# A selective scan with an expert layer: new places for the projection steps, ScalarE's parts and the loads of a batch

### What does this kernel compute?

```python
def reference(x, x_proj_w, dt_proj_w, dt_proj_b, A_log, D_param, gate_w, gate_b, expert_w, expert_b):
    xn = _layernorm(x)                                    # x: (16, 512, 512)
    x_dbl = einsum('bld,kd->blk', xn, x_proj_w)           # 128 + 16 + 16 columns
    delta_un, Bm, Cm = x_dbl[..., :128], x_dbl[..., 128:144], x_dbl[..., 144:]
    delta = softplus(einsum('blr,dr->bld', delta_un, dt_proj_w) + dt_proj_b)
    A = -exp(A_log)                                       # (512, 16)
    # along the sequence, for each of 512 channels and 16 states:
    #   state = exp(delta * A) * state + delta * Bm * xn ;  y = sum over states of state * Cm
    s = y + xn * D_param
    top_idx = top_k(xn @ gate_w + gate_b, 2)              # 8 experts, 2 for each token
    all_out = relu(xn @ expert_w + expert_b)
    g = silu(mean of the 2 chosen rows of all_out)
    return x + s * g
```

### Which lines change?

The steps of the projections get new unit numbers: from 20 on most stand one or two units later, `NS` one later, `NZ0` two earlier. ScalarE's copies, Softplus parts and delta copies get tables of their own in place of fixed lags; the lags between a step and its copy are now 5 to 7 units. A tile's Relu stands 6 units behind the tile, or 7 for tiles at units 16 to 34, in place of 7. `FRONT`, `XD_AT`, `COPY_Y_AT` and `SIG_AT` move by one or two units at some places; the tiles themselves stay where they were, and so do the first batch's own places for steps. On the SyncE queue the next batch's first two weight loads go behind most of the B and C rows, and an `xo` load and a store go to the next batch's start.

```diff
 QUAD = 4
-STEPS = {0: "Z1", 9: "Z2", 16: "NT0", 18: "NT1", 20: "NT2", 22: "NT3", 24: "NX0", 26: "NX1", 28: "Z3",
-         35: "NK", 41: "NR", 42: "NS", 48: "NZ0"}
+STEPS = {0: "Z1", 9: "Z2", 16: "NT0", 18: "NT1", 20: "NT2", 23: "NT3", 25: "NX0", 27: "NX1", 30: "Z3",
+         37: "NK", 41: "NR", 43: "NS", 46: "NZ0"}
 FIRST_STEPS = {0: "Z1", 9: "Z2", 21: "NT0", 23: "NT1", 25: "NT2", 27: "NT3", 29: "NX0", 31: "NX1", 33: "Z3",
                40: "NK", 45: "NR", 46: "NS", 50: "NZ0"}
...
 ORDER = list(STEPS.values())
-COPY_LAG = 6
-DELTA_LAG = 10
-DVE_LAG = 7
-FRONT = {"stats": (2, 3, 4, 5), "var": 5, "root": 8, "apply": (11, 13, 13, 15), "gate": 32, "rank": 38}
+COPY_AT = {6: "Z1", 15: "Z2", 22: "NT0", 24: "NT1", 25: "NT2", 28: "NT3", 31: "NX0", 34: "NX1", 37: "Z3",
+           46: "NR", 48: "NS", 51: "NZ0"}
+FIRST_COPY_AT = {6: "Z1", 15: "Z2", 27: "NT0", 29: "NT1", 31: "NT2", 33: "NT3", 35: "NX0", 37: "NX1", 39: "Z3",
+                 51: "NR", 52: "NS", 56: "NZ0"}
+DELTA_AT = {10: "Z1", 19: "Z2", 41: "Z3", 55: "NZ0"}
+FIRST_DELTA_AT = {10: "Z1", 19: "Z2", 43: "Z3", 60: "NZ0"}
+FRONT = {"stats": (2, 3, 4, 5), "var": 5, "root": 8, "apply": (11, 13, 13, 15), "gate": 34, "rank": 40}
 FIRST_FRONT = {"stats": (11, 11, 12, 12), "var": 13, "root": 16, "apply": (19, 19, 20, 20), "gate": 37, "rank": 44}
-XD_AT = {62: 0, 7: 1, 31: 2, 46: 3}
+XD_AT = {62: 0, 7: 1, 32: 2, 47: 3}
 XD_ADD_AT = 1
 POOL_C = (2, 2, 1, 0)
 TILES = 15
-TILE_AT = {8 + (i * 36) // 10: i for i in range(TILES)}
+TILE_AT = {j: i for i, j in enumerate((8, 11, 15, 18, 22, 26, 29, 33, 36, 40, 44, 47, 51, 54, 58))}
 FIRST_TILE_AT = {14 + (i * 34) // 10: i for i in range(TILES)}
 LAST_TILE_AT = {5 + (i * 34) // 10: i for i in range(TILES)}
 TURN_LEAD = 4
 EVAC_LAG = 1
-RELU_LAG = 7
+RELU_LAG = 6
+BUSY_UNITS = range(16, 35)
 LOAD_LAG = EVAC_LAG
-STORE_LAG = RELU_LAG + 1
+STORE_LAG = 1
 ROWS_AT = (61, 63)
-COPY_Y_AT = {24: 0, 41: 1, 56: 2, 8: 3}
-SIG_AT = ((27, 28, 29), (43, 44, 45), (57, 58, 59), (9, 11, 12))
+SEND_AT = (11, 11)
+COPY_Y_AT = {26: 0, 41: 1, 57: 2, 8: 3}
+SIG_AT = ((28, 29, 30), (43, 44, 45), (58, 59, 60), (9, 11, 12))
 LAST_SIG_AT = ((27, 28, 29), (43, 44, 45), (47, 48, 49), (51, 53, 54))
 FIRST_AT = {3: (0, 1), 4: (2,), 6: (3,)}
...
         def tiles_at(b):
             return FIRST_TILE_AT if is_first(b) else LAST_TILE_AT if is_last(b) else TILE_AT
-        def tiles_before(b):
-            return {} if is_first(b) else FIRST_TILE_AT if is_second(b) else TILE_AT
+        def relus_at(b):
+            return {j + RELU_LAG + (j in BUSY_UNITS): i for j, i in tiles_at(b).items()}
+        def relus_before(b):
+            return {} if is_first(b) else relus_at(b - 1)
+        def copies_at(b):
+            return FIRST_COPY_AT if is_first(b) else COPY_AT
+        def deltas_at(b):
+            return FIRST_DELTA_AT if is_first(b) else DELTA_AT
         def sig_at(b):
             return LAST_SIG_AT if is_last(b) else SIG_AT
...
                             store_out(b - 2, 3)
                     if b > 0 and i == 6:
                         load_xo(b - 1, 1)
-                    if i == 13 and nxt:
-                        next_c(b, 1)
-                        if b < B - 2:
-                            load_x(b + 2)
                     if i + 2 < TILES:
                         load_w(b, i + 2)
-                    elif nxt:
-                        load_w(b + 1, i + 2 - TILES)
                     if b > 0:
+                        if i == 0:
+                            if b > 1:
+                                load_xo(b - 2, 3)
+                                store_out(b - 2, 2)
                         if i == 7:
                             store_out(b - 1, 0)
                         if i == 9:
...
                             if not nxt:
                                 load_xo(b - 1, 3)
                     if nxt:
+                        if i == SEND_AT[b > 0]:
+                            send_bc(b + 1)
                         if i == 11:
-                            send_bc(b + 1)
                             sp.wait_ge(bc_out, (b + 2) * 16)
                             next_b(b, 0)
                         if i == 12:
                             next_b(b, 1)
                             next_c(b, 0)
-                            if b > 0:
-                                load_xo(b - 1, 3)
                         if i == 13:
+                            next_c(b, 1)
+                            if b < B - 2:
+                                load_x(b + 2)
                             next_b(b, 2)
                         if i == 14:
                             next_c(b, 2)
                             next_b(b, 3)
-                            if b > 0:
-                                store_out(b - 1, 2)
                             next_cp(b, 0)
+                            load_w(b + 1, 0)
                             next_c(b, 3)
                             next_cp(b, 1)
+                            load_w(b + 1, 1)
                             next_cp(b, 2)
                     elif i == 13:
                         store_out(b - 1, 2)
...
             def batch(b, par, pair):
                 nxt = not is_last(b)
-                steps, front, sig = steps_at(b), front_at(b), sig_at(b)
-                tiles, before = tiles_at(b), tiles_before(b)
+                front, sig = front_at(b), sig_at(b)
+                tiles, relus, before = tiles_at(b), relus_at(b), relus_before(b)
+                copies, deltas = copies_at(b), deltas_at(b)
                 for j in range(UNITS):
                     if j - LOAD_LAG in tiles and tiles[j - LOAD_LAG] + 2 < TILES:
                         load_rows(b, par, tiles[j - LOAD_LAG] + 2)
                     if j in ROWS_AT and nxt:
                         load_rows(b + 1, 1 - par, ROWS_AT.index(j))
-                    if j - STORE_LAG in tiles:
-                        store_rows(b, par, tiles[j - STORE_LAG])
+                    if j - STORE_LAG in relus:
+                        store_rows(b, par, relus[j - STORE_LAG])
                     if j - STORE_LAG + UNITS in before:
                         store_rows(b - 1, 1 - par, before[j - STORE_LAG + UNITS])
                     if j == front["root"] and nxt:
...
                     for tt in range(TT):
                         if j == front["apply"][tt] and nxt:
                             ln_apply(b + 1, tt)
-                    name = steps.get(j - COPY_LAG)
+                    name = copies.get(j)
                     if name and (nxt or name[0] != "N"):
                         no = step_no(b, name)
                         if name[:2] == "NT":
...
                         elif name == "NS":
                             copy_bc(b + 1, no)
                     for part in range(3):
-                        name = steps.get(j - COPY_LAG - part)
+                        name = copies.get(j - part)
                         if name == "NZ0" and nxt:
                             softplus(b + 1, 0, step_no(b, name), part)
                         elif name and name[0] == "Z":
                             softplus(b, int(name[1]), step_no(b, name), part)
-                    name = steps.get(j - DELTA_LAG)
+                    name = deltas.get(j)
                     if name == "NZ0" and nxt:
                         keep_delta(b + 1, 0)
                     elif name and name[0] == "Z":
...
                         times_d(b + 1, 1 - par, 0)
                     if j - EVAC_LAG in tiles:
                         keep_turned(b, par, tiles[j - EVAC_LAG])
-                    if j - RELU_LAG in tiles:
-                        tile_relu(b, par, pair, tiles[j - RELU_LAG])
-                    if j - RELU_LAG + UNITS in before:
-                        tile_relu(b - 1, 1 - par, pair if par else pair - 1, before[j - RELU_LAG + UNITS])
+                    if j in relus:
+                        tile_relu(b, par, pair, relus[j])
+                    if j + UNITS in before:
+                        tile_relu(b - 1, 1 - par, pair if par else pair - 1, before[j + UNITS])
                     if j in COPY_Y_AT:
                         if COPY_Y_AT[j] < DT - 1:
                             copy_y(b, par, COPY_Y_AT[j])
...
             def batch(b, par, pair):
                 nxt = not is_last(b)
-                steps, front, sig = steps_at(b), front_at(b), sig_at(b)
+                copies, front, sig = copies_at(b), front_at(b), sig_at(b)
                 for j in range(UNITS):
                     scan(b, j)
...
                             gate(b + 1)
                         if j == front["rank"]:
                             rank(b + 1, 1 - par)
-                    name = steps.get(j - DVE_LAG)
+                    name = copies.get(j - 1)
                     if name and name[0] == "Z":
                         delta_u(b, par, int(name[1]))
                     if name == "NZ0" and nxt:
```

### Where does the old version spend its time?

The page is one execution under the profiler, slowest core; times in us unless marked ns, Lnnn a source line. Parts: engine busy times, 40 slices in busy tenths (PEclk is TensorE's granted clock), DMA queues, the critical chain, the costliest instruction groups (busy, mean ns, idle before and its releaser), DMA issues.

```text
span 2199.4 us, 30159 instructions
## 1 busy us (share of the span) xinstructions
PE 1817.0 (83%) x8688; PEld 1184.4 (54%) x8688; DVE 1963.0 (89%) x3114; ACT 1372.0 (62%) x2370; POOL 1863.7 (85%) x1004
## 2 busy tenths in 40 slices
PE   4597887979889788887979879797897979879895
PEld 2364655646556455554646546464564646546553
DVE  4688899898999989899898999989899898998997
ACT  3456667575666666666566666656666666675664
POOL 2867998888889888998888988888898988988896
PEclk8699999999999999999999999999999999999997
DMA  6769799798978989798797997989799897997995
GB/s 226 290 220 367 229 334 312 252 345 249 346 272 277 338 248 360 244 309 320 246 368 234 328 302 258 339 254 357 247 295 347 251 357 229 320 323 238 375 293 153
DMA packets 279350, 640.76 MB, mean 291 GB/s; under 512 B 22272, under 2 KB 22784, under 8 KB 268944
## 3 DMA queue, kind: packets, MB, share of 16 engines
q1 hardware_dynamic: 185776, 446.36, 58.3%
q10 hardware_dynamic: 68832, 125.34, 15.8%
q0 software_dynamic: 24576, 67.13, 11.0%
HBM read 516.58 MB, written 122.16 MB: 290 GB/s over the span
## 4 chain that ended last, share of the span: by engine, by line
PE 34%; DVE 25%; issue 15%; ACT 10%; POOL 9%; DMA 5%; ACTq 1%; SPq 0%; DVEq 0%; POOLq 0%
PE z_ps L1094 17%; DVE scan_ps L935 9%; DVE p_sb L945 5%; POOL dbx L495 5%; PE y_ps L1110 4%; PE proj_ps L1044 4%; DVE h_sb L935 3%; ACT scan_ps L645 3%; PE y_ps L1127 3%; PE xt_ps L1079 2%; POOL pp_sb L506 2%; DVE stats L796 2%; POOL xs_rows L517 2%; DMA xn<-in_x 1%; PE proj_ps L1036 1%
## 5 line engine op out<-in xcount | busy, mean ns | idle before, releaser
L495 POOL TENSOR_TENSOR dbx<-b_sb,u_sb 128x1024 f32<-128x1024 f32 x512 | 1240.7, 2557 | 118.8 <-DMA b_sb<-bc_rows 49.1
L1094 PE MATMUL z_ps<-w_sb,xsT 128*128 128x512 f32 x1920 | 913.4, 621 | 88.0 <-ACT r_sb L666 83.0
L935 DVE TENSOR_TENSOR_SCAN scan_ps<-scan_ps,dbx 128x512 f32<-128x512 f32 x704 | 847.6, 1220 | 83.7 <-ACT scan_ps L645 62.8
L645 ACT ACTIVATE scan_ps<-delta,a_sb 128x512 f32<-128x512 f32 x1024 | 700.7, 689 | 349.0 <-DVE p_sb L945 293.1
L1094 PEld LDWEIGHTS z_ps<-w_sb,xsT 128*128 128x128 f32 x1920 | 363.9, 200 | 474.6 <-issue 460.1
L1110 PE MATMUL y_ps<-ident,p_sb 128*128 128x128 f32 x2816 | 419.9, 283 | 172.3 <-DVE p_sb L945 171.9
L506 POOL TENSOR_TENSOR pp_sb<-h_sb,c_sb 128x1024 f32<-128x1024 f32 (+1 forms) x192 | 412.8, 2150 | 140.0 <-PE y_ps L1127 68.5
L1110 PEld LDWEIGHTS y_ps<-ident,p_sb 128*128 128x128 f32 x2816 | 333.7, 144 | 314.9 <-DVE p_sb L945 218.1
L945 DVE TENSOR_TENSOR p_sb<-scan_ps,c_sb 128x512 f32<-128x512 f32 x704 | 472.6, 671 | 29.2 <-PE y_ps L1110 29.2
L935 DVE TENSOR_TENSOR_SCAN h_sb<-scan_ps,dbx 128x512 f32<-128x512 f32 x320 | 387.9, 1212 | 51.5 <-ACT scan_ps L645 50.9
L660 ACT ACTIVATE xsT<-xt_ps 128x512 f32<-128x512 f32 x240 | 141.7, 590 | 93.8 <-issue 54.5
(11 more groups left out here) (114 smaller groups left out, 1346.8 us busy)
## 6 DMA issues: line engine op xcount, KB each, us to landing
w_sb<-in_ew SPq DMA_DIRECT2D x240, 1024.0 KB, 7.9
b_sb<-bc_rows SPq DMA_DIRECT2D x64, 1024.0 KB, 13.7
ys_rows<-r_sb ACTq DMA_DIRECT2D x240, 256.0 KB, 6.6
xs<-xs_rows ACTq DMA_DIRECT2D x238, 256.0 KB, 6.2
c_sb<-bc_rows SPq DMA_DIRECT2D x64, 512.0 KB, 15.3
xn<-in_x SPq DMA_DIRECT2D x16, 1024.0 KB, 15.9
c_sb<-bc_rows SPq DMA_DIRECT2D x16, 1024.0 KB, 18.0
xo<-in_x SPq DMA_DIRECT2D x64, 256.0 KB, 8.0
```

Source lines behind the costliest of these rows:

```text
L495: nc.gpsimd.tensor_tensor(dbx[:, k % DBX_PAIRS], b_sb[:, 2 * m:2 * m + 2, :], u_sb[:, dt % 2, :].unsqueeze(1).to_broadcast([P, 2, T]), ALU ...
L645: nc.scalar.activation(scan_ps[:, bank_of(j), :], delta[:, dt % 2, :], ACT.Exp, scale=a_sb[:, dt, n:n + 1]).then_inc(da_ready, 1)
L935: nc.vector.tensor_tensor_scan(state, bank, dbx[:, j // 2 % DBX_PAIRS, r % 2, :], 0.0, ALU.mult, ALU.add).then_inc(scanned, 1)
L1094: nc.tensor.matmul(z_ps[:], xsT[:, slot, c, :], w_sb[:, i % WRING, c, :], start=(c == 0), stop=False)
```

### How fast was the old version?

| | |
|---|---|
| time, median of 3 runs (lowest to highest) | 2204.69 us (2202.8 to 2206.23) |
| the profiled execution's own time; its span | 2201.18 us; 2199.4 us |
| VectorE (DVE) busy | 1963.0 us, 89% |
| GpSimd (POOL) busy | 1863.7 us, 85% |
| TensorE matmul (PE) busy | 1817.0 us, 83% |
| ScalarE (ACT) busy | 1372.0 us, 62% |
| DMA, mean rate | 291 GB/s |
| chain that ended last, by engine | PE 34%, DVE 25%, issue 15%, ACT 10%, POOL 9%, DMA 5% |
| PE's matmuls of the expert tiles (L1094) | 913.4 us busy; 83.0 us idle before them, for ScalarE's Relu (L666) |
| granted TensorE clock, mean | 0.947 |

### Did it help?

The kernel now needs 1.5% less time.

The kernel after the change takes 2169.55 us (median of 4 runs, 2166.68 to 2175.2), beside 2205.46 us (2202.8 to 2208.9) before. The ratio is 0.9853, with a 95% interval of 0.9834 to 0.9872: faster by 1.5%, 36 us. The prediction was 2158 us, with a range of 2118 to 2198 us.

The account below looks back on a forecast made before the run. The prediction took VectorE to set the pace, held up by ScalarE's late exponentials behind copies waiting for TensorE. It summed 2204.7 - 57 + 10 to about 2158 us, range 2118 to 2198 us.

Parts of the forecast that it names:

- VectorE sets the pace and loses its time behind ScalarE, which waits for TensorE at its copies: VectorE busy 1963 of 2199 us; ScalarE held 71.9 us at token copies, 32.5 us at B and C rows.
- A tile between the two token projections helps: On TensorE: with the spread steps and later copies, it should remove most of 71.9 us and part of 32.5 us.
- Half of the 113.7 us that VectorE waits for exponentials is won, 57 us: VectorE's scans waiting for ScalarE's exponentials, 62.8 + 50.9 us: half was claimed as gain, 57 us.
- Give back 10 us, in part for Relus placed a unit earlier: Loss of 10 us for earlier Relus outside the busy stretch and for TensorE, whose work there stays the same.
- Rows ahead of weights: nothing: B and C rows loaded before weights help GpSimd; VectorE waits only 20.8 us for it, so no gain counted.
- The strongest way to be slower: TensorE is full whatever the order, and the idle time only moves: In the projection stretch, later copies hold the bank and next tiles are pushed: about 2215 us; chance of slower 0.14.

### Why was the prediction right in sign and range, and where it failed?

The change made the kernel 36 us faster (2205.46 to 2169.55 us, ratio 0.9853); 47 us were forecast. The main cause is that ScalarE and TensorE, which work in order and hand results to each other through single PSUM banks, now come to these hand-overs with less waiting on both sides: ScalarE waits 32.4 us at the token copies in place of 71.9, TensorE 28.5 us for the Relu in place of 83.0. VectorE, which sets the pace, waits 22.8 us less for ScalarE's exponentials, 23.1 us less for TensorE to free a product slot and 14.7 us less for GpSimd; 12.1 us at the ranking and 17.7 us in the gate's one-hot writes (eight small VectorE writes a batch) were given back.

It takes the new steps, the placed copies and the new Relus together. With copies back at a fixed six units behind their steps the kernel takes 2196.96 us, 27 us of the 36 lost; the Relus' old places cost 27 us too (2205.19 beside 2178.38 us, both with the old load order); the new Relus alone make the kernel before slower, 2213.09 us. These parts don't add up: the Relus are worth their 27 us only with the new places there, and the copies' places were not tried without the rest. Of the 27 us for the Relus, 5.6 us lay ahead of the first scan in the profiled executions, where nothing was changed; a regular batch differs by 1.71 us (133.17 beside 131.46).

- *VectorE sets the pace and loses its time behind ScalarE, which waits for TensorE at its copies.* This held. ScalarE's waits at the token copies fell from 71.9 to 32.4 us, at the copy of the B and C rows from 32.5 to 1.7 us. But the exponentials are not the only way from there to VectorE: with the copies at fixed lags it waits as little for exponentials (89.0 us beside 90.9) and loses at what it needs of TensorE, 18.6 us more at the ranking and 8.9 us more at the product slot.
- *A tile between the two token projections helps.* This held, and more strongly than thought. With the second projection ahead of the tile and the bank freed in time, the changed kernel takes 2267.81 us. This is the worth of the tile among the change's other places, not what its absence cost the kernel before, where the copies stood elsewhere; and of the 98 us over the whole change 45.5 us lie in the one-hot writes, which GpSimd holds.
- *Half of the 113.7 us that VectorE waits for exponentials is won, 57 us.* This term was mis-sized: the wait fell to 90.9 us, by 22.8 us. As much came from a wait that the sum left out, VectorE's for a free product slot, which fell by 23.1 us, from 29.2 to 6.1 us. The new places did that, and not the Relus: with new places alone the wait is 6.1 us, though TensorE still waits 107.3 us for Relus, and with new Relus alone it is 30.0 us, though TensorE waits only 11.6 us for them.
- *Give back 10 us, in part for Relus placed a unit earlier.* For the Relus this had the wrong sign. With the new steps they are worth up to 27 us, since TensorE's wait for the tile's bank falls from 107.3 to 29.7 us. What was given back lay elsewhere: 17.7 us in the gate's one-hot writes, held while GpSimd works, and 12.1 us at the ranking of the gate's choices, which waits 14.0 us for TensorE in place of 1.9. Misses of opposite sign made the sum look better than its parts; that it came within 12 us of the measured time is in part luck.
- *Rows ahead of weights: nothing.* It is worth about 9 us, barely clear of the noise: with the old load order the kernel takes 2178.38 us, ratio 0.9887 [0.9865, 0.9909] beside 0.9853 [0.9834, 0.9872]. The regular batch is as long either way (131.46 us); the gain lies in the second batch (5.0 us) and behind the last batch's first scan (4.5 us).
- *The strongest way to be slower: TensorE is full whatever the order, and the idle time only moves.* TensorE is still 9.00 us busy of 9 in two stretches of a batch, and VectorE still loses 1.4 and 0.9 us there. That is why only part came in, but the idle time did not all come back.

Not separated: the steps' new places from those of the front and of the sigmoid parts, and the seventh unit for Relus in the busy stretch.

### What carries over to other kernels?

In a kernel whose engines work in order, the place of a part on the engine in the middle has two costs: too early, and the engine stands at it with all behind it waiting; too late, and the producer's buffer stays full. Here one unit, 2 us, either way decided about 27 us in 2200, and changes that were worth nothing or less alone (ratios 1.0007 and 1.0044) gave 1.1% together, 1.5% with the new load order; so try such moves jointly, and read both waits, the consumer's for the producer and the producer's for the buffer, before judging one. Look at the mean duration of small instructions too: a wait can hide in busy time.

### What did the runs show of the hardware?

A small VectorE instruction can be held by GpSimd with no idle time in the profile. In the run with the second projection ahead of the tile, a write of nine numbers a partition took 5.05 us and ended when three GpSimd products in a row had ended (836.89 + 7.57 = 844.46 us; 839.46 + 5.05 = 844.51 us):

```profile
836.89 7.57 POOL L513 TENSOR_TENSOR dbx<-b_sb,u_sb 128x1024 f32<-128x1024 f32 x3
...
839.46 5.05 DVE L880 TENSOR_SCALAR hot<-iota,topf 128x9 f32<-128x9 f32 x1
```

The Trainium skill, "SBUF — State Buffer", section "SBUF: two separate sides", says that VectorE's operations in a two-port mode, or with two SBUF inputs against a GpSimd operation that reads SBUF, and GpSimd's share a port pair, which the first to start holds for its whole instruction. The trace agrees that the write is held, as tensor_scalar and, in the changed kernel with these writes as tensor_tensor, too (up to 1859 ns, 163 ns in the middle); whether the tensor_scalar ran in a two-port mode, no run shows. The trace also shows a hold over more than the one product that was running, since each takes about 2.5 us. The scans and products by C, which read one input from PSUM, kept their lengths beside GpSimd's work (means of 1218 and 672 ns, 1220 and 671 before).

TensorE's clock: after 2.62 us of waiting in that run the granted clock was 0.64 from 821 to 825 us and 0.67 from 825 to 831 us, which lies between the levels of 1.2 and 2.4 GHz, so most of both was spent at 1.2 GHz. The projection's first eight matmuls behind the wait still took 1.41 us, its next eight 2.61 us, and the tile's eight 5.34 us where they take 3.60 us later. A wait of 1.01 us for the same copy in the kernel before left both sets of eight at 1.41 us.

In the lead-in, which no change touched, the same eight matmuls took 2.61 us in the run with the new places alone and 1.41 us in the run with the old load order, and the first scan began at 51.0 and 45.4 us. Differences of 5 us between single executions can come from there. The windows there show a granted clock of 1.00 in both, but this is no reading: the traces' first clock records stand at 77.1 and 27.1 us. The matmuls' own times tell more: 2.58 us in both runs near 23 us, then 1.92 and 1.41 us in the second of them once its first record, at full clock, had come. So the first run's lead-in seems to have gone through at the lower level; what decides it stays open.
